# Four-deep block rings and staging on VectorE in the routed experts of a gated cross-attention kernel

**Profile.** How to read it: one execution, slowest core, us unless ns; L and a number is a source line. 1 busy time by engine, 2 the same in 40 slices (tenths; PEclk the granted TensorE clock), 3 DMA queues, 4 the chain that set the end, 5 groups by cost and what they waited for, 6 DMA issues and landing times.

```text
span 787.3 us, 12036 instructions
## 1 busy us (share of the span) xinstructions
PE 481.3 (61%) x3866; PEld 406.8 (52%) x3866; DVE 278.4 (35%) x933; ACT 283.8 (36%) x612; POOL 304.5 (39%) x376
## 2 busy tenths in 40 slices
PE   3183887867786876723646666557666657158552
PEld 1062665755675654613635666546556656147441
DVE  4152546444554453421312333223233333022224
ACT  4161665544553553412422333333333334023110
POOL 7023132827365532445152111135554543700451
PEclk9995969787877796755978889997988899679766
DMA  4978754637472750021444554554555552110111
GB/s 150 233 205 220 178 153 103 184 116 194 114 215 65 208 176 24 25 83 46 123 130 114 159 153 129 143 154 135 150 147 140 140 146 79 52 34 28 44 48 43
DMA packets 67191, 98.02 MB, mean 125 GB/s; under 512 B 9848, under 2 KB 55160, under 8 KB 66104
## 3 DMA queue, kind: packets, MB, share of 16 engines
q1 hardware_dynamic: 58296, 80.97, 37.6%
q0 software_dynamic: 6672, 14.30, 6.5%
q10 hardware_dynamic: 2160, 1.97, 0.7%
HBM read 59.52 MB, written 36.96 MB: 123 GB/s over the span
## 4 chain that ended last, share of the span: by engine, by line
PE 35%; DMA 18%; DVE 14%; another core or an unknown queue 11%; issue 8%; SPq 7%; POOL 3%; ACT 3%; POOLq 0%; DVEq 0%; ACTq 0%
DMA probs<-rows_by_expert 12%; PE psum L1295 6%; PE psum L1112 4%; PE psum L1129 4%; DVE max_cols L766 3%; DMA q_split<-q_parts 3%; PE psum L1094 2%; PE psum L1275 2%; DVE x_all L996 2%; SPq L402 2%; SPq L396 2%; SPq L385 2%; DVE probs L957 2%; PE psum L1348 2%
## 5 line engine op out<-in xcount | busy, mean ns | idle before, releaser
L517 POOL DMA_INDIRECT v_pad<-outs_by_block,back_row x96 | 91.5, 953 | 97.2 <-DVE x_all L996 69.5
L450 POOL DMA_INDIRECT rows_by_expert<-xn_all,row_of x96 | 93.1, 970 | 35.8 <-issue 27.0
L504 POOL CAST k_heads<-w 128x512 fp32r x76 | 46.6, 617 | 150.5 <-PE psum L1287 149.2
L1275 PE MATMUL psum<-ident_sb,probs 128*128 128x128 f32 x152 | 36.8, 330 | 96.3 <-DMA probs<-rows_by_expert 96.2
L1295 PE MATMUL psum<-probs 128*128 128x128 f32 x608 | 94.3, 307 | 0.0
L668 ACT ACTIVATE k_heads<-psum 128x256 fp32r<-128x256 f32 x76 | 29.0, 383 | 170.0 <-PE psum L1275 166.2
L1295 PEld LDWEIGHTS psum<-probs 128*128 128x128 f32 x608 | 88.9, 223 | 0.0
L594 ACT ACTIVATE probs<-psum 77x512 f32<-77x512 f32 x128 | 69.6, 587 | 41.0 <-PE psum L1112 28.1
L951 DVE TENSOR_TENSOR k_heads<-psum,k_heads 128x256 fp32r<-128x256 f32 x76 | 32.1, 423 | 129.8 <-ACT k_heads L668 123.9
L766 DVE TENSOR_REDUCE max_cols<-psum 128x4 fp32r<-128x312 f32 x128 | 55.8, 476 | 60.7 <-PE psum L1094 51.1
L1275 PEld LDWEIGHTS psum<-ident_sb,probs 128*128 128x128 f32 x152 | 18.7, 159 | 107.0 <-DMA probs<-rows_by_expert 106.7
(11 more groups left out here) (146 smaller groups left out, 868.0 us busy)
## 6 DMA issues: line engine op xcount, KB each, us to landing
k_heads<-k_split SPq DMA_DIRECT2D x24, 624.0 KB
probs<-in_packs SPq DMA_DIRECT2D x76, 193.0 KB
k_split<-k_masked SPq DMA_DIRECT2D x8, 1248.0 KB
probs<-rows_by_expert SPq DMA_DIRECT2D x76, 128.0 KB
outs_by_block<-probs SPq DMA_DIRECT2D x76, 128.0 KB
q_stack<-q_split SPq DMA_DIRECT2D x24, 256.0 KB
q_split<-q_parts SPq DMA_DIRECT2D x8, 512.0 KB
rows_by_expert<-zeros SPq DMA_DIRECT2D x17, 128.0 KB, 4.8
```

Of the source, the lines that this page charges most:

```text
L450: nc.gpsimd.indirect_dma_start(xd[:, :], bass.IndirectOffsetOnAxis(ap=row_of[:, r, m:m + 1], axis=0), xn2_all[:, r * GB + m // K, :], None ...
L517: nc.gpsimd.indirect_dma_start(back[:, j % 2, m, :], None, yd[half][:, :], bass.IndirectOffsetOnAxis(ap=back_row[:, j, b * K + k:b * K + k ...
L1275: ins = nc.tensor.transpose(psum[:, u % 2, c * P:(c + 1) * P], x_rows[u % 3][:, c, :], ident_sb[:])
```

**Old kernel.**

| what | value |
|---|---|
| three runs, median (lowest to highest) | 792.35 us (786.29 to 797.6) |
| the profiled execution, its own time | 789.17 us |
| its span in the trace | 787.3 us |
| mean granted clock of TensorE | 0.818 |
| busy: TensorE, VectorE, ScalarE, GpSimd | 481.3, 278.4, 283.8, 304.5 us |
| 96 scatters on GpSimd (L450) | 93.1 us, 970 ns each |
| 96 gathers on GpSimd (L517) | 91.5 us, 953 ns each |
| 76 staging copies on GpSimd (L504) | 46.6 us, 617 ns each |
| idle time of TensorE before the transposes of rows (L1275), most of it for the rows' DMA | 96.3 us |
| share of the chain that ended last: wait for the rows' DMA | 12% |

**Task.**

```python
# x: (32, 128, 128), ctx_1024: (32, 77, 128), 16 heads, 15 routed experts, top 3
x = x + jnp.tanh(g_xattn[0]) * _L0_xattn_ref(_layernorm(x), ctx_1024, ctx_1024, wq, wk, wv, wo)

def _L0_ffn_ref(x, ...):            # x: 4096 tokens of 128
    shared_enc = _expert_stack(x, sW1, sb1, sW2, sb2).sum(0)      # 128 -> 512 -> 128, exact gelu
    weights = jax.nn.softmax(x @ gW + gb, axis=-1)
    topv, topi = jax.lax.top_k(weights, 3)
    gated = (jax.nn.one_hot(topi, 15) * topv[..., None]).sum(axis=-2)
    router_out = _expert_stack(x, rW1, rb1, rW2, rb2)             # 15 times 128 -> 256 -> 128
    return shared_enc + jnp.einsum('ebtd,bte->btd', router_out, gated) + x

x = x + jnp.tanh(g_ffn[0]) * _L0_ffn_ref(_layernorm(x), ...)
```

**Patch.** All four rings of the block loop (rows, second weights, results, staged first weights) are four deep, and lie in other buffers than before, those of the attention's front. SyncE reads one packed word for three blocks in place of one row number for each, and asks for rows four blocks ahead. VectorE, not GpSimd, copies the chosen first weights into the ring, with a read of its own table of experts. GpSimd's scatters go out in ones and twos during attention, each behind a step of the softmax; the last 32 go out one for each block of the loop. The gathers start six blocks into the second half, one for each block, and two groups are combined inside the loop in place of four.

```diff
+    NW = -(-NB // 3)
+    NX = NY = 4
...
+    EARLY = 2
...
-        w1_now = [k_flat[:, r * 4 * P:(r + 1) * 4 * P].rearrange("p (m c f) -> p m c f", m=2, c=CR) for r in range(3)]
-        xs_hi, xs_lo = ([k_flat[:, (12 + 4 * m) * P + r * BLK:(12 + 4 * m) * P + (r + 1) * BLK] for r in range(2)] for m in range(2))
-        s_hi, s_lo = ([k_flat[:, (20 + 8 * m) * P + r * GT:(20 + 8 * m) * P + (r + 1) * GT] for r in range(2)] for m in range(2))
+        s_hi, s_lo = ([k_flat[:, 2 * m * GT + r * GT:2 * m * GT + (r + 1) * GT] for r in range(2)] for m in range(2))
+        m_flat = k_masked[:].rearrange("p m h k -> p (m h k)")
+        w1_now = [m_flat[:, r * 4 * P:(r + 1) * 4 * P].rearrange("p (m c f) -> p m c f", m=2, c=CR) for r in range(NX)]
+        q_flat = q_parts[:].rearrange("p m t -> p (m t)")
+        xs_hi, xs_lo = ([q_flat[:, (2 * m + r) * BLK:(2 * m + r + 1) * BLK] for r in range(2)] for m in range(2))
+        raw_flat = w_raw[:].rearrange("p r c f -> p (r c f)")
+        x_rows = [raw_flat[:, r * BLK:(r + 1) * BLK].rearrange("p (c d) -> p c d", c=BC) for r in range(NX)]
+        pack_now = [xn[:].rearrange("p b d -> p (b d)")[:, 0:WPK], xnT[:, 0:WPK], k_parts[:].bitcast(F32).rearrange("p m k -> p (m k)")[:, 0:WPK],
+                    ctx_buf[:].rearrange("p u k -> p (u k)")[:, 0:WPK]]
         p_flat = probs[:].rearrange("p r t -> p (r t)")
-        x_rows = [p_flat[:, r * BLK:(r + 1) * BLK].rearrange("p (c d) -> p c d", c=BC) for r in range(3)]
-        y_rows = [p_flat[:, r * BLK:(r + 1) * BLK].rearrange("p (c d) -> p c d", c=BC) for r in range(3, 6)]
-        pack_now = [p_flat[:, 6 * BLK + r * WPK:6 * BLK + (r + 1) * WPK] for r in range(3)]
-        hid = [p_flat[:, 6 * BLK + 3 * WPK + r * CR * BLK:6 * BLK + 3 * WPK + (r + 1) * CR * BLK].rearrange("p (c t) -> p c t", c=CR) for r in range(2)]
-        hid_s = [p_flat[:, r * CS * GT:(r + 1) * CS * GT].rearrange("p (c t) -> p c t", c=CS) for r in range(2)]
+        y_rows = [p_flat[:, r * BLK:(r + 1) * BLK].rearrange("p (c d) -> p c d", c=BC) for r in range(NY)]
+        hid = [p_flat[:, (NY + r * CR) * BLK:(NY + (r + 1) * CR) * BLK].rearrange("p (c t) -> p c t", c=CR) for r in range(2)]
+        hid_s = [p_flat[:, (1 - r) * CS * GT:(2 - r) * CS * GT].rearrange("p (c t) -> p c t", c=CS) for r in range(2)]
...
             for u in range(NU):
-                half = u // NB
-                if u % NB == 0:
-                    sp.wait_ge(table_ready, 2 * (half + 1))
+                half, v = divmod(u, NB)
+                if v == 0:
+                    sp.wait_ge(table_ready, 3 * (half + 1))
                     sp.wait_ge(scattered[half], HALF * GB * K * 16)
                     sp.wait_ge(pads_in[half], E * 16)
                     sp.wait_ge(spare_in, 2 * 16)
-                    if half == 0:
-                        sp.wait_ge(av_done, B)
-                row = sp.value_load(block_row[0:1, u:u + 1], min_val=half * E * AREA, max_val=(half + 1) * E * AREA - BLK)
-                if u >= 3:
-                    sp.wait_ge(turned, u - 2)
-                sp.dma_start(x_rows[u % 3], xd[bass.ds(row, BLK), :].rearrange("(p c) d -> p c d", c=BC)).then_inc(rows_in[u % 3], 16)
-                if u >= 3:
-                    sp.wait_ge(y_ready, u - 2)
-                sp.dma_start(pack_now[u % 3], packs[bass.ds(row // AREA - E * half, 1), :, :].rearrange("e p f -> p (e f)")).then_inc(pack_in[u % 3], 16)
-                if u >= 3:
-                    store_rows(u - 3)
-            for u in range(NU - 3, NU):
+                if u == 0:
+                    sp.wait_ge(w1_ready, PIECES)
+                    sp.wait_ge(xT_done, NG)
+                    sp.wait_ge(q_done, NG)
+                    sp.wait_ge(v_done, NG)
+                    sp.wait_ge(k_masks_done, NG)
+                if v % 3 == 0:
+                    word = sp.value_load(block_words[0:1, half * NW + v // 3:half * NW + v // 3 + 1], min_val=0, max_val=(1 << 24) - 1)
+                code = word // (1 << 16) if v % 3 == 2 else word // (1 << 8) % 256 if v % 3 == 1 else word % 256
+                if u >= NX:
+                    sp.wait_ge(turned, u - NX + 1)
+                sp.dma_start(x_rows[u % NX], xd[bass.ds(code * BLK + half * HALF_ROWS, BLK), :].rearrange("(p c) d -> p c d", c=BC)
+                             ).then_inc(rows_in[u % NX], 16)
+                if u >= NX:
+                    sp.wait_ge(y_ready, u - NX + 1)
+                sp.dma_start(pack_now[u % NX], packs[bass.ds(code // (AREA // BLK), 1), :, :].rearrange("e p f -> p (e f)")).then_inc(pack_in[u % NX], 16)
+                if u >= NY:
+                    store_rows(u - NY)
+            for u in range(NU - NY, NU):
                 store_rows(u)
 
             for j in range(NG):
-                if j < HALF:
+                if j < EARLY:
...
-                if o == 2 and r >= 0:
-                    scatter(r, 0, 2)
                 if o == 3 and r >= 0:
-                    scatter(r, 2, 6)
+                    pool.wait_ge(exp_done, t * HG + 3)
+                    scatter(r, 0, 1 if t < B - 1 else 4)
                 if o == 0 and r >= 1:
-                    scatter(r - 1, 6, 8)
+                    pool.wait_ge(exp_done, t * HG + 1)
+                    scatter(r - 1, 1, 3)
+                    pool.wait_ge(exp_done, t * HG + 3)
+                    scatter(r - 1, 3, 5)
                 if o == 1 and r >= 1:
-                    scatter(r - 1, 8, 12)
+                    pool.wait_ge(exp_done, t * HG + 1)
+                    scatter(r - 1, 5, 7)
+                    pool.wait_ge(exp_done, t * HG + 3)
+                    scatter(r - 1, 7, 9)
+                if o == 2 and r >= 1:
+                    pool.wait_ge(exp_done, t * HG + 1)
+                    scatter(r - 1, 9, 11)
+                    pool.wait_ge(exp_done, t * HG + 3)
+                    scatter(r - 1, 11, 12)
                 if t % 3 == 2 and t // 3 < PIECES:
                     trail_w1(t // 3)
-
-            scatter(NG - 3, 6, 12)
-            pow2(NG - 1)
-            scatter(NG - 2, 0, 12)
-
-            def stage(u):
-                row = pool.value_load(block_row[0:1, u:u + 1], min_val=(u // NB) * E * AREA, max_val=((u // NB) + 1) * E * AREA - BLK)
-                if u >= 3:
-                    pool.wait_ge(l1_done, (u - 2) * CR)
-                nc.gpsimd.tensor_copy(w1_now[u % 3], w1[:, :, bass.ds((row // AREA - u // NB * E) * CR + CS, CR), :]).then_inc(staged, 1)
 
             def gather(j, first, end):
                 half = j // HALF
@@ -510,32 +530,23 @@
                     if j >= 2:
                         pool.wait_ge(combined, (j - 1) * K)
                     if j % HALF == 0:
-                        for q in range(3):
-                            pool.wait_ge(rows_out[q], 16 * len(range(q, NB * (half + 1), 3)))
+                        for q in range(NY):
+                            pool.wait_ge(rows_out[q], 16 * len(range(q, NB * (half + 1), NY)))
                 for m in range(first, end):
                     k, b = divmod(m, GB)
                     nc.gpsimd.indirect_dma_start(back[:, j % 2, m, :], None, yd[half][:, :],
                                                  bass.IndirectOffsetOnAxis(ap=back_row[:, j, b * K + k:b * K + k + 1], axis=0)).then_inc(back_in[j % 2], 16)
 
-            pool.wait_ge(table_ready, 2)
-            pool.wait_ge(w1_ready, PIECES)
-            pool.wait_ge(st_done, B * HG)
-            for u in range(NB):
-                stage(u)
-                if u == 10:
-                    scatter(NG - 1, 0, 12)
-            pool.wait_ge(table_ready, 4)
-            stage(NB)
-            stage(NB + 1)
-            stage(NB + 2)
+            later = [(NG - 3, m) for m in range(4, GB * K)] + [(r, m) for r in (NG - 2, NG - 1) for m in range(GB * K)]
+            pow2(NG - 1)
+            for u, (r, m) in enumerate(later):
+                pool.wait_ge(xs_hi_ready, u + 1)
+                scatter(r, m, m + 1)
             done = 0
-            for u in range(NB + 3, NU):
-                stage(u)
-                if u - NB >= 4:
-                    more = min(HALF * GB * K, (u - NB - 3) * 3 // 2)
-                    while done < more:
-                        gather(done // 12, done % 12, done % 12 + 1)
-                        done += 1
+            for u in range(NB + 6, NU):
+                pool.wait_ge(xs_hi_ready, u + 1)
+                gather(done // 12, done % 12, done % 12 + 1)
...
+            def stage(u):
+                half, v = divmod(u, NB)
+                if v == 0:
+                    dve.wait_ge(table_ready, 3 * (half + 1))
+                e = dve.value_load(block_expert[0:1, half * 3 * NW + v:half * 3 * NW + v + 1], min_val=0, max_val=E - 1)
+                if u >= NX:
+                    dve.wait_ge(l1_done, (u - NX + 1) * CR)
+                nc.vector.tensor_copy(w1_now[u % NX], w1[:, :, bass.ds(e * CR + CS, CR), :]).then_inc(staged, 1)
+
```

(105 more changed lines are left out.)

7 lines of the change are left out of this document (3 added, 4 removed).

**Predicted.** The prediction took the loop to be bound by a circular chain of waits through three-deep rings. From 792 us, loop -68, its start -13, attention scatters -4 and tail +15 gave 722 us, 8 times in 10 between 690 and 757 us.

**Effect.** Run time went down by 14.0%.

The changed kernel takes 683.08 us, the kernel before 792.99 us (medians of ten runs each); the ratio is 0.8595, 95% interval 0.8541 to 0.865. Some executions run slower than the rest of the same kernel: the ratios leave them out, and the profiled execution of the changed kernel (691.27 us, with a span of 689.4 us) is one of them, 8 us above the median, so that its stretches can be too long by some us.

The account below looks back on a forecast made before the run.

Parts of the forecast that it names:

- The loop: Loop over 76 routed blocks: four-deep rings let a turn carry three blocks, 2.9 us a block, removing about 68 us.
- The start of the loop: Loop start waits 16.87 us for staging behind GpSimd's scatters; staging on VectorE instead gives back about 13 us.
- Thinner scatters in attention: GpSimd's scatters during attention, made thinner, may give 4 us.
- The tail: Shared feed-forward behind the loop: sixteen more gathers, some hidden behind shared work, cost an estimated 15 us.
- The way to slower: VectorE's in-order read and staging copy hold results (+15 us), tail pays two full groups (+43): 833 us; chance slower 0.04.

**Why the prediction was wrong.**

The forecast was 722 us within 690 to 757 us; the kernel took 683 us, 110 us less than before and not 70 us. The direction and the two main places were right; two terms of the sum were too small: that of the scatters in attention (4 us, measured 18 us) and that of the loop (68 us, measured 80 us).

**The main cause of the measured gain is the depth of the rings.** With three buffers in place of four and everything else as changed, the kernel took 765.1 us (ratio to the kernel before 0.9561, against 0.8595 with four): depth is (0.9561 - 0.8595) x 793 = 77 us of the 111 us. The second cause is the pacing of the scatters in attention: with them in runs again the kernel took 712.3 us, (0.8971 - 0.8595) x 793 = 30 us. Either figure can be off by 7 to 9 us by its interval. Each part was taken out alone and never both, so that the two make up the whole is not shown. Moving the staging copies back to GpSimd, or SyncE's reads back to one for each block, showed nothing.

**The loop: mechanism right, size too small.** The prediction said that a turn of the ring (the chain of waits that leads from one fetch of rows to the next) carries two blocks with three buffers and three with four, so that a block would cost 2.9 us in place of 3.8 us, 68 us in all. A block took 2.79 us after 3.85 us, 80 us less; the other kernels with four buffers took 2.61 to 2.76 us. The 6.91 us that were taken for a turn were the shortest of five in a row, which took 7.5 us in the mean. Chain of waits of the kernel before, first and last of these fetches:

```profile
612.05 3.28 DMA probs<-rows_by_expert
...
649.68 2.15 DMA probs<-rows_by_expert
```

In the changed kernel two turns took 10.90 and 8.02 us; the rows' wait in them was 3.5 to 4.1 us in place of 2.2 to 3.3 us, at 189 GB/s in place of 137, which is about 1 us of the growth. But they opened four and three blocks, seven in 18.92 us, 2.7 us each. TensorE's busy time for the same matmuls fell from 182 to 162 us, at a granted clock of 0.93 in place of 0.88 of full speed. The Trainium skill, page "DMA: Bandwidth & Descriptors", section "Anatomy of one DMA — SWDGE (gpsimd) path", fits a DMA on GpSimd's path as 2.0 us fixed plus the bytes at 436 GB/s; by that 128 KB would take an estimated 2.3 us. Rows come by SyncE's path, and the trace is near that in the loop of the kernel before (2.57 us in one fetch) and well above it in the changed one (3.49 to 4.08 us).

**The start of the loop: 13 us was right, the reason was not.** It was put down to VectorE's staging in place of GpSimd's. From the last power that GpSimd computes for attention to the first layer 1 it took 5.65 us in place of 18.1 us, 12.45 us less. But with staging on GpSimd again the loop started just as early (333.16 us against 334.19 us), 3.7 us after that power. In the kernel before, twelve scatters stand ahead of the copies in GpSimd's program, and the trace has them from 349.18 to 364.1 us; in the changed kernel they go out inside the loop. That this is what helped follows from the order of the program and these rows; no run put these scatters alone back.

**Thinner scatters in attention: 4 us was the step that failed.** Attention ended 18.2 us sooner in the profile, and putting the runs back cost 30 us; attention then ended 8 us later even than in the kernel before, for a reason that no run shows. The prediction gave the term neither a row nor a reason. What the runs showed in its place: a run of scatters 1.26 us apart holds up other engines. With the runs put back, ScalarE stood for 6.51 us and VectorE for 7.83 us beside one of them, 4.9 and 5.5 us of it after the records of the matmuls that they needed had ended. Giving GpSimd about 1 us of other work after each scatter, in the old places, took the ratio to the kernel before from 0.8971 to 0.8608, some 29 us. The kernel before had shown the same picture. Timeline of its last run of twelve scatters in attention:

```profile
324.73 1.03 POOL L450 DMA_INDIRECT rows_by_expert<-xn_all,row_of  x1 [0.21 <-issue]
...
338.69 0.96 POOL L450 DMA_INDIRECT rows_by_expert<-xn_all,row_of  x1 [0.30 <-issue]
341.82 0.38 ACT L600 ACTIVATE oT<-psum 128x256 f32<-128x256 f32 x1 [8.40 <-remote]
341.86 0.35 DVE L783 SCALAR_TENSOR_TENSOR x_all<-psum,tanh_g,x_all 128x128 f32<-128x128 f32 x1 [7.19 <-remote]
```

Such waits, which the profile calls "remote" because it finds no releaser, by kernel:

| scatters of attention | "remote" waits of ScalarE and VectorE, 140 us to the end of attention | start of attention's last power |
|---|---|---|
| kernel before: in runs | 20, 65.0 us | 346.8 us |
| changed, runs put back | 19, 66.9 us | 354.5 us |
| changed, spread but with no wait | 15, 38.4 us | 344.7 us |
| changed kernel | 9, 23.5 us | 328.5 us |
| runs with a pause after each | none | 328.6 us |

The prediction read one such wait in the tail (32.61 us) and did not look for them in attention.

**The tail (the shared expert behind the loop): the size came out.** Sixteen more gathers behind the loop were to cost 15 us; the tail grew by 12.9 us. A group of twelve takes 636.59 - 614.40 = 22.2 us, after 21.4 us, so sixteen would be some 30 us; how much of it would hide behind shared work was a guess that came out, and no run isolates it. Timeline of the tail of the changed kernel:

```profile
614.40 0.94 POOL L537 DMA_INDIRECT v_pad<-outs_by_block,back_row  x1 [8.21 <-DVE x_all L1023]
...
618.60 3.73 PE L1379 MATMUL psum<-w_shared,probs 128*128 128x128 f32 x32
...
628.15 0.94 POOL L537 DMA_INDIRECT v_pad<-outs_by_block,back_row  x1 [0.30 <-issue]
630.64 0.69 DVE L1069 TENSOR_TENSOR v_pad<-psum,xn_all 128x512 f32<-128x512 f32 x1 [16.39 <-issue]
...
631.38 0.60 ACT L714 ACTIVATE k_heads<-psum 128x512 fp32r<-128x512 f32 x1 [11.89 <-remote]
...
636.59 0.94 POOL L537 DMA_INDIRECT v_pad<-outs_by_block,back_row  x1 [7.50 <-DVE x_all L1023]
```

By its records TensorE ends the matmuls at 622.3 us, and the sum that needs them starts at 630.64 us, 1.6 us after the last gather of the run. It looks like what the runs of scatters did in attention, but pauses between gathers were not tried.

**The way to slower** was that VectorE's register read and staging copy would hold the results. VectorE's busy time in the loop rose from 88 to 118 us, and the copies do lie in the turns of the changed kernel; but with them back on GpSimd a block took 2.76 us, so they cost nothing that the runs can measure.

**What to carry to other kernels.**

When a loop's chain goes in a circle through a ring of buffers, count the blocks that one turn carries: here a fourth buffer in each ring bought 77 us, while the changes to the steps in the circle (the read, the engine that stages) bought nothing measurable. Take the length of a turn as the mean of several, not from one. Try a pause between indirect DMAs that GpSimd issues back to back beside work of other engines, even if GpSimd is idle otherwise: here 64 pauses of 1.05 us gave back some 29 us. Where the trace shows engines waiting for a producer whose records have ended, look at what else ran through that stretch, and look for the same picture in every stage.

**What the runs showed of the hardware.**

In attention, while GpSimd issues indirect DMAs 1.26 us apart, ScalarE and VectorE stand for up to 8.4 us at a time with no releaser in the profile (19 and 20 such waits, 66.9 and 65.0 us, in the two kernels with long runs), and TensorE stands behind them; with the scatters 2.3 us apart there was not one such wait. In the tail a shared sum stands still until 1.6 us after the last of twelve gathers. What is shared (the semaphores of TensorE's matmuls, the supply of instructions, the writing of descriptors) stays open: no run here separates these, and the ends of matmuls are modelled in the profile. With four buffers in each ring the loop moved its bytes at 189 GB/s, with waits of 3.5 to 4.1 us for the rows; with three and all else alike it was 140 GB/s and 2.3 to 3.2 us.
